# Attention with an FFN branch: q, k and v products in halves, and another order of score products within a step

**Trace summary.** One profiled execution on the slowest core, in us unless ns is written; L12 is line 12 of the kernel. 1 busy time (PEld: TensorE's weight loads), 2 busy tenths in 40 slices (PEclk: granted clock), 3 DMA queues, 4 the chain that ended last, 5 costly groups with the idle time before them and its releaser, 6 DMA issues.

```text
span 505.6 us, 15188 instructions
## 1 busy us (share of the span) xinstructions
PE 423.9 (84%) x5004; PEld 182.7 (36%) x5004; DVE 416.0 (82%) x689; ACT 367.6 (73%) x814; POOL 307.7 (61%) x386
## 2 busy tenths in 40 slices
PE   0643769999889988998889988999999999999994
PEld 0432422334333433343333333343433333333332
DVE  4899897898889888888889888988898989898721
ACT  2555337777788787877878777877787788788781
POOL 4375473676777776676767666766677776732223
PEclk9995557999999999999999999999999999999997
DMA  9435024242424241515142322414242424140010
GB/s 239 125 115 156 1 89 121 69 124 66 137 75 118 78 123 55 154 53 156 53 146 63 121 87 84 124 64 125 73 135 73 117 75 128 54 138 23 26 43 21
DMA packets 82540, 48.34 MB, mean 96 GB/s; under 512 B 4164, under 2 KB 80327, under 8 KB 82503
## 3 DMA queue, kind: packets, MB, share of 16 engines
q1 hardware_dynamic: 74182, 43.67, 28.5%
q10 hardware_dynamic: 8320, 4.19, 3.0%
HBM read 26.09 MB, written 17.30 MB: 86 GB/s over the span
## 4 chain that ended last, share of the span: by engine, by line
PE 50%; DVE 21%; ACT 14%; issue 11%; DMA 2%; ACTq 1%; DVEq 0%; POOL 0%; POOLq 0%
PE ps_values L1043 16%; PE ps_cols L1012 14%; DVE maxima L859 10%; ACT probs L620 8%; PE ps_side L1063 7%; PE ps_side L1104 4%; PE ps_side L1069 3%; ACT turned L636 3%; PE ps_side L1081 2%; DMA xg<-in_L_attn_x 2%; DVE stats L710 2%; PE ps_side L1098 2%; DVE heads L875 2%; ACT v_pad L657 2%; DVE inverse L869 1%
## 5 line engine op out<-in xcount | busy, mean ns | idle before, releaser
L859 DVE TENSOR_REDUCE maxima<-ps_rows 128x4 f16<-128x1024 f32 x256 | 309.4, 1226 | 45.2 <-PE ps_rows L989 42.5
L620 ACT ACTIVATE probs<-ps_cols 128x512 f32<-128x512 f32 x512 | 279.4, 603 | 53.4 <-PE ps_cols L1012 51.2
L1043 PE MATMUL ps_values<-probs,v_pad 128*32 128x256 f32 x2048 | 165.0, 394 | 4.6 <-ACT valuesT L666 1.3
L1012 PE MATMUL ps_cols<-q_stack,k_stack 32*128 32x256 f16 x1024 | 141.4, 275 | 28.3 <-ACT probs L620 22.6
L989 PE MATMUL ps_rows<-k_stack,q_stack 32*128 32x256 f16 x1024 | 141.2, 282 | 4.4 <-DVE maxima L859 2.4
L1012 PEld LDWEIGHTS ps_cols<-q_stack,k_stack 32*128 32x128 f16 x1024 | 45.0, 92 | 124.6 <-ACT probs L620 68.6
L504 POOL TENSOR_SCALAR x_magic<-x_magic 128x256 f32<-128x256 f32 x32 | 12.9, 404 | 121.8 <-DVE x_magic L909 78.8
L1043 PEld LDWEIGHTS ps_values<-probs,v_pad 128*32 128x32 f32 x2048 | 41.4, 108 | 61.0 <-issue 60.2
L636 ACT ACTIVATE turned<-ps_side,bias_cols 128x256 f32<-128x256 f32 x64 | 26.8, 469 | 28.6 <-PE ps_side L1063 28.6
L989 PEld LDWEIGHTS ps_rows<-k_stack,q_stack 32*128 32x128 f16 x1024 | 43.9, 93 | 9.9 <-DVE maxima L859 5.0
L467 POOL TENSOR_TENSOR turned<-turned,table 128x512 f32<-128x512 f32 x32 | 40.8, 1274 | 9.9 <-ACT turned L636 9.8
(11 more groups left out here) (99 smaller groups left out, 451.3 us busy)
## 6 DMA issues: line engine op xcount, KB each, us to landing
q_stack<-scratch_q SPq DMA_DIRECT2D x32, 256.0 KB, 3.3
k_stack<-scratch_k SPq DMA_DIRECT2D x32, 256.0 KB, 3.5
xg<-in_L_attn_x ACTq DMA_DIRECT2D x8, 512.0 KB, 5.3
xc<-xnT SPq DMA_DIRECT2D x16, 256.0 KB, 2.4
scratch_q<-parts SPq DMA_DIRECT2D x16, 256.0 KB, 2.5
scratch_k<-parts SPq DMA_DIRECT2D x16, 256.0 KB, 2.5
x_rows<-in_L_attn_x SPq DMA_DIRECT2D x32, 128.0 KB, 2.1
out<-result SPq DMA_DIRECT2D x32, 128.0 KB, 2.0
```

What stands on the lines that cost most here:

```text
L620: nc.scalar.activation(probs[:, h % 8, :], ps_cols[:, h % 2, :], ACT.Exp, scale=SCALE)\
L859: v.tensor_reduce(to, ps_rows[u % 2][:], AX.X, ALU.max, negate=True).then_inc(rows_reduced, 1)
L1012: ins = mm(ps_cols[:, j, kt * SEQ:(kt + 1) * SEQ], k_stack[rows, buf, t, kt * P:(kt + 1) * P], q_stack[rows, buf, t, :], start=True, stop= ...
L1043: ins = mm(ps_values[32 * j:32 * j + 32, g * SEQ:(g + 1) * SEQ], v_pad[:, buf, kt, h, :], probs[:, h % 8, kt * SEQ:(kt + 1) * SEQ], start= ...
```

**Timings so far.**

| | us |
|---|---|
| median of three runs | 508.11 (507.55 to 513.57) |
| the profiled execution, its own time | 507.43 |
| its span in the trace | 505.6 |
| TensorE (PE) busy | 423.9 (84%) |
| VectorE (DVE) busy | 416.0 (82%) |
| ScalarE (ACT) busy | 367.6 (73%) |
| GpSimd (POOL) busy | 307.7 (61%) |

**Computes.**

```python
def attn(x, Wq, bq, Wk, bk, Wv, bv, Wo, bo):      # x: 32 batches x 256 rows x 128, f32
    q = rope(x @ Wq.T + bq)
    k = rope(x @ Wk.T + bk)
    v = x @ Wv.T + bv
    # 16 heads of 8
    scores = einsum('bhqd,bhkd->bhqk', q, k) / sqrt(8)
    vals = einsum('bhqk,bhkd->bhqd', softmax(scores), v)
    return vals @ Wo.T + bo
...
xn = layernorm(x)
return x + attn(xn, ...) + ffn(xn, Wf, bf)         # ffn: one 128x128 product of fp8-rounded operands
```

**Patch.** q, k and v products become two side jobs each (q0, q1, k0, k1, v0, v1), with a half of the product and half of the scalar engine's copy; two batches have 14 side jobs instead of 11 (in an odd batch every step has one). In a step the columns of the first bank stand with all four row products, then come the value products, then the columns of the second bank (`late_scores`), then the side job. GpSimd's rotation starts from the second half of q or k.

```diff
-EVEN = {1: ("turn_heads", -2), 2: ("out", -2), 4: ("turn_maxima", 1), 5: ("turn_values", -1), 6: ("k", 4)}
-ODD = {1: ("turn_heads", -2), 2: ("out", -2), 3: ("v", 1), 4: ("turn_maxima", 1), 5: ("turn_values", -1),
-       6: ("q", 5)}
+EVEN = {1: ("turn_heads", -2), 2: ("out", -2), 3: ("k0", 4), 4: ("turn_maxima", 1), 5: ("turn_values", -1),
+        6: ("k1", 4)}
+ODD = {0: ("v0", 1), 1: ("turn_heads", -2), 2: ("out", -2), 3: ("v1", 1), 4: ("turn_maxima", 1),
+       5: ("turn_values", -1), 6: ("q0", 5), 7: ("q1", 5)}
...
-                pool.wait_ge(side_read, side("qk"[c], it, k))
+                pool.wait_ge(side_read, side(("q1", "k1")[c], it, k))
...
-                    for two in range(2):
-                        cols = slice(two * SEQ, (two + 1) * SEQ)
-                        ins = nc.scalar.activation(turned[:, c, 0, cols], ps_side[:, cols], ACT.Identity,
-                                                   bias=bias_cols[:, two, c:c + 1])
+                    ins = nc.scalar.activation(turned[:, c, 0, two * SEQ:(two + 1) * SEQ], ps_side[:, 0:SEQ],
+                                               ACT.Identity, bias=bias_cols[:, two, c:c + 1])
...
                 await_rows(it, k, s)
-                for j in range(2):
-                    await_cols(it, k, s, j)
-                    for half in range(2):
-                        score_cols(it, k, s, j, half)
+                await_cols(it, k, s, 0)
+                for half in range(2):
+                    score_cols(it, k, s, 0, half)
+                    for j in range(2):
                         score_rows(it, k, s, j, half)
+
+            def late_scores(it, k, s):
+
+                await_cols(it, k, s, 1)
+                for half in range(2):
+                    score_cols(it, k, s, 1, half)
...
-                    for two in range(2):
-                        for b in range(2):
-                            ins = mm(ps_side[b * P // 2:(b + 1) * P // 2, two * SEQ:(two + 1) * SEQ],
-                                     w[:, two * P // 2:(two + 1) * P // 2], xc[:, r, b * SEQ:(b + 1) * SEQ],
-                                     start=True, stop=True)
+                    for b in range(2):
+                        ins = mm(ps_side[b * P // 2:(b + 1) * P // 2, 0:SEQ], w[:, two * P // 2:(two + 1) * P // 2],
+                                 xc[:, r, b * SEQ:(b + 1) * SEQ], start=True, stop=True)
...
                     scores(it, k, s)
                     sum_values(it, k, s)
+                    late_scores(it, k, s)
                     side_job(it, k, s)
```

More of the change, by code:

```diff
@@ L51 @@
 LARGEST_OF_GROUPS = {(-4, 1): 1, (-4, 3): 2, (-4, 5): 3, (-4, 6): 4, (-4, 7): 5, (-3, 0): 6, (-2, 6): 7}
-FIRST_JOBS = {(-4, 3): ("q", 0), (-4, 5): ("k", 0), (-4, 7): ("largest_w", 0), (-1, 1): ("largest_x", 0), (-2, 5): ("q", 2), (-2, 6): ("k", 2), (-1, 0): ("v", 0),
-              (-1, 4): ("turn_maxima", 0), (-1, 6): ("q", 4), (-1, 7): ("weight8", 0)}
+FIRST_JOBS = {(-4, 2): ("q0", 0), (-4, 3): ("q1", 0), (-4, 4): ("k0", 0), (-4, 5): ("k1", 0),
[3 rows of a table added]
 def job_at(n, k, s):
@@ L328, in load_xc @@
                     pass_wait(sp, sp_passed)
-                    if due(count := side("v", it, k - 4)):
+                    if due(count := side("v1", it, k - 4)):
                         sp.wait_ge(side_written, count)
@@ L625, in side_job @@
                 j = k + ahead
-                if name not in ("q", "k", "v", "turn_maxima", "turn_heads") or not exists(it, j):
+                if name not in ("q0", "q1", "k0", "k1", "v0", "v1", "turn_maxima", "turn_heads") or not exists(it, j):
                     return
                 act.wait_ge(side_written, side(name, it, j))
-                if name in ("q", "k"):
-                    c = int(name == "k")
+                if name in ("q0", "q1", "k0", "k1"):
+                    c, two = int(name[0] == "k"), int(name[1])
                     if due(count := (it * 2 + j // 2) * 2 + c - 1):
                         act.wait_ge(pool_rotated, count)
-                    for two in range(2):
-                        cols = slice(two * SEQ, (two + 1) * SEQ)
-                        ins = nc.scalar.activation(turned[:, c, 0, cols], ps_side[:, cols], ACT.Identity,
-                                                   bias=bias_cols[:, two, c:c + 1])
+                    ins = nc.scalar.activation(turned[:, c, 0, two * SEQ:(two + 1) * SEQ], ps_side[:, 0:SEQ],
+                                               ACT.Identity, bias=bias_cols[:, two, c:c + 1])
                 elif name == "turn_maxima":
@@ L651, in side_job @@
                     act.wait_ge(pool_filled, 4)
-                    for b in range(2):
[L653 to L657, removed]
+                    b = int(name[1])
+                    src = ps_side[:, 0:SEQ].rearrange("p (a e j d) -> p a e j d", e=2, j=4, d=HEAD)
+                    dst = v_pad[:, (j + b) % UNROLL].rearrange("p kt (g e j) c -> p (kt g) e j c", e=2, j=4)
+                    for e in range(2):
+                        ins = nc.scalar.copy(dst[:, :, e, :, 16 * e:16 * e + HEAD], src[:, :, e])
                 ins.then_inc(side_read, 1)
@@ L1039, in sum_values @@
                         pe.wait_ge(values_copied, count)
-                    pe.wait_ge(side_read, side("v", it, k - k % 2))
+                    pe.wait_ge(side_read, side("v1", it, k - k % 2))
                 for j in range(4):
@@ L1057, in side_job @@
                 r = (j // 2) % 2
-                if name in ("q", "k"):
-                    w = (wqT, wkT)[int(name == "k")]
+                if name in ("q0", "q1", "k0", "k1"):
+                    w, two = (wqT, wkT)[int(name[0] == "k")], int(name[1])
                     pe.wait_ge(xc_loaded[r], (it + j // 4 + 1) * 16)
-                    for two in range(2):
-                        for b in range(2):
-                            ins = mm(ps_side[b * P // 2:(b + 1) * P // 2, two * SEQ:(two + 1) * SEQ],
-                                     w[:, two * P // 2:(two + 1) * P // 2], xc[:, r, b * SEQ:(b + 1) * SEQ],
-                                     start=True, stop=True)
-                elif name == "v":
+                    for b in range(2):
+                        ins = mm(ps_side[b * P // 2:(b + 1) * P // 2, 0:SEQ], w[:, two * P // 2:(two + 1) * P // 2],
+                                 xc[:, r, b * SEQ:(b + 1) * SEQ], start=True, stop=True)
+                elif name in ("v0", "v1"):
+                    b = int(name[1])
                     pe.wait_ge(xc_loaded[r], (it + j // 4 + 1) * 16)
-                    for i in range(4):
-                        ins = mm(ps_side[:, i * P:(i + 1) * P], xc[:, r, i * P:(i + 1) * P], wvT[:],
-                                 start=True, stop=True)
+                    for i in range(2):
+                        ins = mm(ps_side[:, i * P:(i + 1) * P], xc[:, r, b * SEQ + i * P:b * SEQ + (i + 1) * P],
+                                 wvT[:], start=True, stop=True)
                 elif name == "turn_maxima":
```

**Estimate beforehand.** It took TensorE's serial order, with its waits for exponentials, to set the pace. A batch went from 13.2 to 13.8 us, over 32 batches 19 us more, or 527 us; it predicted 526 us, 506 to 546.

**After the run.** The kernel now needs 56.1% more time.

The changed kernel takes 808.1 us (median of four runs, 794.79 to 821.72) against 508.2 us before (507.55 to 513.57). The ratio is 1.561, with a 95% interval of 1.546 to 1.575; it goes by the two shorter of the four runs. The profiled execution took 794.81 us, with a span of 792.8 us.

What follows compares the result with a forecast made beforehand.

Steps and rivals of the forecast that it cites:

- the time of a batch: Steady batches, 100 to 470 us: 13.2 - 2.2 + 2.6 + 0.2 = 13.8 us if every wait went away, 0.6 us more a batch.
- late pair: Second bank's two column products, a third group in each step: about 0.32 us a step, 8 x 0.32 = 2.6 us a batch.
- the lead-in hardly changes: The stretch ahead of the batches: claimed to stay nearly as it was, with no time added for it.
- some waits left over: A batch's values wait until old ones are copied out behind a later-starting exponential, so some waits remain; no size given.
- the 62.1 us for which weight loads had waited: TensorE's column weight loads, 100 to 470 us, waiting for exponentials: the change can take away at most 2.2 us a batch.
- The three more jobs in two batches: Side jobs from halving q, k and v: an estimated 0.15 us each, 0.2 us a batch.
- the long jobs were behind some of the waits: Long q, k and v jobs hold the scalar engine back for its next exponentials, causing some of the 2.2 us a batch.

**Why the prediction was wrong.**

The prediction was 526 us (506 to 546), with the slower side as the likelier; the direction was right and the size was not: 808.1 us.

**The main cause: TensorE's clock stays at half.** In the kernel before, the granted clock goes from 0.50 (1.2 GHz) to 1.00 (2.4 GHz) at about 83 us, in the first batch, and stays there to the last batches. In the changed kernel it stays at 0.50 until about 735 us, and a batch takes 23.4 us instead of 13.2. With 24 dense products put once into the first batch of the changed kernel, 7.2 us of work that nobody needs, the clock rose at 83 us, stayed at 1.00, and the kernel took 546.2 us. Less those 7.2 us, the changed kernel at the full clock would take about 539 us (an estimate); so of the 300 us of loss, by the medians, about 269 are the clock and 31 the change itself.

**The step that failed** is the time of a batch. The prediction added up 13.8 us from durations read at the full clock (13.2 us a batch before, 0.32 us for a late pair, the second bank's two column products that now come behind the value products) and took that clock for given; a loss of the clock stood in no term of the sum. The changed kernel ran at 0.50, and a batch took 23.4 us. The words "the lead-in hardly changes" hold for its length: the first column product starts at 74.36 us, against 73.97 before. But the clock of the kernel before rises only after that, at 83 us, and the prediction never asked which work had raised it. The trace of the changed kernel carries the mark: its column products take 402 ns in the mean instead of 272, while an exponential on the scalar engine takes 598 ns against 603.

**Both parts are needed for it.** With the new order alone, q, k and v whole, the clock rose at 90 us, right behind a whole k job of 1.98 us (548.0 us). With the halves alone and the old order it rose between 80 and 85 us (496.3 us). Before it rose there and in the kernel before, TensorE had run steps of eight score products side by side. The changed kernel has neither of the two: its six and two products stand apart wherever a step has a side job, and its dense side jobs are half as long. That this is what the clock missed is an inference from where it rose. Two runs fit it. With the first steps freed of side jobs, but in the new order and with halves, it stayed at 0.50 to the end (821.1 us). With the second head's row products moved to the late pair, so that no pair stands alone, it rose in the steady steps, at 164 us in the profiled execution (588.2 us); there single steps of eight products side by side had passed earlier without a rise. Halving also put a job into nearly every step, and no run tells the length of the jobs from their number. How much of which work the clock asks for was not measured and stays open, and so does why it rose at 735 us in the changed kernel, some 36 us behind its last k job.

**The trap belongs to the new steps, not to the start.** When TensorE of the kernel before was made to wait 11 us in the fourth batch, its clock fell to 0.50 and was back within three steps; that kernel took 519.9 us. The new steps hold the full clock when they have it (1.00 from 85 to 450 us behind the burst), and for hundreds of microseconds they don't get it when they lack it.

The Trainium skill, "TensorE: Matmul & The Clock Gate", section "What's actually happening", says that the throttled state is the default and that activity releases it. The traces agree where TensorE stood still: in the pause of 11 us its clock fell to 0.50. They also show that the busy time of the profile does not tell whether it is released: 49.64 us of 50 at a clock of 0.50.

**At the full clock the sum came close, in part by luck.** Behind the burst a batch takes 14.3 us (830 column products in 370 us); the prediction put it at 13.8 us or more, with some waits left over. The late pair was priced at 0.32 us a step; behind the burst it takes 0.31 us from its first product to the next job. The Trainium skill, "TensorEngine Tiling (Array Packing)", section "Key Properties", says that a change of the tiling mode drains the engine. The trace fits this in part: the two products start some 0.12 us apart (0.39 us for both, 0.27 for one), and the job behind them starts at 0.31, later than a third product at that pace would (0.24) but ahead of the pair's recorded end; no run here shows the reason.

But two large terms of the sum were too big, and their errors offset each other. TensorE's share of the stretch from 100 to 470 us, in the kernel before, behind the burst, and with the halves alone:

```profile
100.00:470.00 370.00, 336.12 (x4284) 141.07 (x4280) 320.07 (x390) 294.11 (x640) 243.36 (x298) 1.00 0.32 97
...
100.00:470.00 370.00, 350.40 (x3996) 138.69 (x3989) 301.74 (x362) 294.02 (x599) 234.60 (x285) 1.00 0.31 93
...
100.00:470.00 370.00, 348.90 (x4394) 141.76 (x4386) 328.72 (x401) 302.07 (x656) 246.88 (x303) 1.00 0.32 98
```

The prediction took the 62.1 us for which weight loads had waited as time that TensorE could win, 2.2 us a batch. But its idle time ahead of the columns was only 25.1 us, 0.9 us a batch; a load can wait without the products standing still (in the changed kernel loads waited 127.7 us, with no idle time of TensorE there). Behind the burst all its idle time is 0.8 us a batch, against 1.2 before, since the waits moved: none ahead of the columns, but 19.6 us in the stretch ahead of the value products (4.1 before), mostly for the exponentials that now start later. Its busy time rose from 12.0 to 13.5 us a batch: 1.5 us, where the sum had 2.6 for the late pairs and 0.2 for the halves.

**The halves on their own are a gain.** With the old order kept they save 12 us in all (496.3 us), and a batch takes 12.8 us against 13.2. The three more jobs in two batches, charged with 0.2 us a batch, add about 0.1 us of busy time (12.1 against 12.0 us), and TensorE's idle time falls from 1.2 to 0.7 us a batch, for half of that ahead of the columns goes: 25.1 to 13.6 us. That the long jobs were behind some of the waits was right.

**What to carry to other kernels.**

Read the granted clock before summing durations, and ask what in the kernel raised it: a change that breaks up that work can cost far more than the work itself. A step order can hold the full clock and still be unable to get it; then a short burst of dense products, once, is worth trying, and a recorded busy share near 100% is no sign that the clock is up. Test the parts of a change one by one: here one half of it was a gain of 2.3%.

**What the runs showed of the hardware that was not expected.**

The same instruction stream stands at either clock level for hundreds of microseconds, depending on what ran once at the start: 0.50 from 75 to about 735 us without the burst, 1.00 from 85 to 450 us with it. At 0.50, TensorE's recorded busy time is near the whole of a stretch (49.64 of 50 us), at 1.00 less (47.65 of 50 us), so busy time ranks the two the wrong way round. Three score products on three quarters of the rows start together, as four do, and a group of six takes as long to the values (0.33 us at the full clock) as a group of eight (0.34 us).

The granted clock at the start of a trace has to be held against durations: in the kernel before it reads 1.00 from 20 to 30 us, but a whole q job takes 1.98 us there, as it does at 70 us at 0.50, and 1.08 us at 258 us at 1.00.
